# A flow-update block on one NeuronCore: three reduced-precision products for its 3x3 convolution, ScalarE's transposed input ahead of two x copies, and the maximum's subtraction on GpSimd

## Chip, cores and metric

One Trainium2 chip, one core. The metric is device time in microseconds (us) for one execution of the program, the median of several; lower is better. Inputs are drawn from a fixed seed, and the output is compared with a float32 reference.

## What is computed

`x` is 4 images of 64 channels and 256x256 pixels. From the mean over channels come slope and direction (a Sobel filter), from these 8 flow logits per pixel, and three rounds refine them: softmax over the 8, a 3x3 convolution of 16 channels (the weights and the first logits) to 32, a 1x1 convolution back to 8. The final weights make two maps that scale two halves of a second 3x3 convolution of `x` itself, and a 1x1 convolution fuses all. Cut to that:

```python
h = lrelu(bn_eval(conv(terrain, tfp_w1, tfp_b1), bn1_g, bn1_b))
flow_pref_logits = conv(h, tfp_w2, tfp_b2)
cur = flow_pref_logits
for _ in range(3):
    w = softmax(cur, axis=1)
    u = concatenate([w, flow_pref_logits], axis=1)
    d = lrelu(bn_eval(conv(u, fuc_w1, fuc_b1, pad=1), bn2_g, bn2_b))
    cur = cur + conv(d, fuc_w2, fuc_b2)
final_fw = softmax(cur, axis=1)
convergence = sigmoid(calculate_inflow(final_fw))
entropy = -sum(final_fw * log(final_fw + 1e-08), axis=1) / log(8.0)
gully, ridge = split(conv(x, carver_w, carver_b, pad=1), 2, axis=1)
fused = conv(concatenate([x, convergence * gully, entropy * ridge], axis=1), fusion_w, fusion_b)
return x + fused
```

## The kernel before, in words

The images are cut into 64 blocks of 16 rows. The program is a list of 591 slots, written out by hand; each engine walks through all slots in order and does in each what the tables at the top of the file give it (`CONV_AT`, `SOFT_AT`, `UPDATE_AT`, `PIECE_AT`, ...). A block's steps lie at fixed distances from slot 8b, so that the work repeats every 8 slots. **Slots are named here by their number modulo 8 (slot 0 to slot 7), and a slot begins with TensorE's convolution product in it.** Eight slots are one period and finish one block. From slot 69 on each slot holds one main tile, 512 pixels by 128 outputs; before that TensorE fills in with two idle products (`keep_warm`). There is no scheduler: an engine that waits holds back all that stands behind it in its own order.

TensorE in a slot (loop at the end of its function): `conv(s)`, the flow convolution's product CP <- WT, K1 (L1054), in f32; `turn(s+1)`, four transposes of the next tile's input into TP (L1100), which wait until GpSimd has written the rows (`rows_done`) and ScalarE has read the last TP; transposes or a hidden layer into HP; `main(m)`, 14 products in f32r (the reduced float32 of the matrix engine), first PX (L1112), then nine L1118, three L1120, L1121 and L1122; and in slots 2, 5 and 7 `second_layers` (L1068, L1064), which wait for ScalarE.

ScalarE in a slot: KT <- HP (L739, after slots 2, 5 and 7), three copies of a piece of x (XL L763, XH L764, XS L767; six of eight slots), SU, which the trace calls SZ, from PX (L774), WT <- TP for the next slot's convolution (L780), a hidden layer HD (L708), LC <- CP (L796, in slots 0 and 3) or the leaky ReLU of D (L801), and in slots 1, 3, 4 and 6 the exponential of E (L805).

VectorE in a slot: T and PX from the last main tile (L896, L899), the softmax's sum SM and its reciprocal (L908, L909, the slot after an exponential), D <- CP (L918), new logits (L929, L945), the output tile XO <- PX, SZ (L955), and in slots 1, 3, 4 and 6 the maximum (L969) and E <- CUR or LE minus it (L971).

GpSimd in a slot: a step of the next band's mean (L597, L606, L611), the softmax's product E <- E, MX (L623), its own half of the x piece (XH L649, XL L651, XS L654), then `rows` (L580, L582, L586, L590), which copies weights into the convolution's row tiles and waits between two copies for the halo, neighbours' columns that SyncE's queue moves by DMA.

```python
            for s in S.slots():
                conv(s)
                turn(s + 1)
                ...
                if s in S.hp:
                    hp(S.hp[s])
                m = S.tile_at(s)
                if m is not None:
                    main(m)
                elif s < MAIN_AT:
                    keep_warm()
                if s in S.group:
                    second_layers(s)
```

Of the kernel before, what the change touches and what calls it, by code (L numbers as in the profile page):

```python
# [7 lines left out]
f32 = mybir.dt.float32  # L8
# [5 lines left out]
P = 128  # L14
C = 64
# [55 lines left out]
def shifted(view, pattern, offset=0):  # L71
    return bass.AP(view.tensor, view.offset + offset, [list(view.ap[0])] + pattern)
# [114 lines left out]
def program(nc, B, x, vec, tfp1, w2p, mask, fuc1, fuc2, carver, wfgr, wfx, ident, ce, out):  # L187
# [3 lines left out]
    with ctx:  # L191
        def sb(name, shape, dt=f32):
            return ctx.enter_context(nc.sbuf_tensor(name, shape, dt))
# [4 lines left out]
        def sem(name):  # L198
            return ctx.enter_context(nc.semaphore(name))
# [10 lines left out]
        K1 = sb("K1", [P, 2, P])  # L210
# [31 lines left out]
        WT = sb("WT", [P, 2, BANK])  # L242
# [26 lines left out]
        MT = CBf[0:QPX * PARTS, 2048:2048 + 4 * P].rearrange("p (k m) -> p k m", k=4)  # L269
        LCf = LC[:].rearrange("p g n -> p (g n)")  # L270
# [28 lines left out]
        wt_made = sem("wt_made")  # L299
        conv_made = sem("conv_made")  # L300
# [60 lines left out]
        def by_pixel(t):  # L361
            return t.rearrange("p c (h k) -> p c h k", k=FL)
# [168 lines left out]
        def _(pool):  # L531
# [12 lines left out]

            w1, w1h, w1l = (W1[:, n * C:n * C + C] for n in range(3))
# [81 lines left out]
            for s in S.slots():  # L627
# [49 lines left out]
        def _(act):  # L677
            for dst, src in [(VEC[:], vec), (ID[:], ident), (MK, mask), (CW, carver), (WF, wfgr), (WFX, wfx),
                             (W2P[:], w2p), (K1[:], fuc1), (K2[:], fuc2)]:
                act.dma_start(dst, src).then_inc(weights_loaded, 16)  # L680
# [70 lines left out]
            for s in S.slots():  # L751
# [3 lines left out]
                if piece is not None:  # L755
                    b, q = piece
                    if q % 3 == 0:
                        act.wait_ge(x_loaded[q // 3], x_count[b, q // 3])
                    if b > 0:
                        act.wait_ge(sums_made, (b - 1) * TPB + PIECE_FREE[q] + 1)  # L760
                    lines = slice(q * PSL, q * PSL + PSL)
                    above = max(1, q * PSL)
                    nc.scalar.activation(XL[C:P, lines], XF[:, lines], ACT.Copy).then_inc(hi_made, 1)  # L763
                    nc.scalar.activation(XH[C:P, above - 1:q * PSL + PSL - 1], XF[:, above:q * PSL + PSL],  # L764
                                         ACT.Copy).then_inc(hi_made, 1)
                    low = slice(max(2, q * PSL), q * PSL + PSL)
                    nc.scalar.activation(XS[C:P, low.start - 2:low.stop - 2], XF[:, low, 1:1 + W],  # L767
                                         ACT.Copy).then_inc(hi_made, 1)
# [6 lines left out]
                if s + 1 in S.conv:  # L775
                    n = S.conv_no[S.conv[s + 1]]
                    act.wait_ge(turned, n)
                    if n > 2:
                        act.wait_ge(conv_made, n - 2)
                    nc.scalar.activation(WT[:, n % 2], TP[:], ACT.Copy).then_inc(wt_made, 1)  # L780
# [49 lines left out]
        def _(dve):  # L830
# [54 lines left out]
            for s in S.slots():  # L885
# [34 lines left out]

                b = S.block_at(s, LOGITS_AT)
# [35 lines left out]
                if s in S.soft:  # L957
                    r, b = S.soft[s]
                    n = S.soft_no[r, b]
                    e, mx = E[:, n % 2], MX[:, n % 2]  # L960
                    if r == 0:
                        dve.wait_ge(lw_made, b + 1)
                        src = by_pixel(LE[:])
                    else:
                        dve.wait_ge(updated, update_no[r, b])
                        src = by_pixel(cur(b))
                    if n > 2:
                        dve.wait_ge(rows_done[S.soft_order[n - 3][0]], S.soft_order[n - 3][1] + 1)
                    c.step(nc.vector.tensor_reduce(mx.rearrange("p (c h) -> p c h", c=2), src, AXX, ALU.max))  # L969
                    over = shifted(mx, [[CR, 2], [1, CR], [0, FL]])  # L970
                    nc.vector.tensor_tensor(by_pixel(e), src, over, ALU.subtract).then_inc(exp_in, 1)  # L971
# [28 lines left out]
        def _(pe):  # L1000
# [45 lines left out]
            def conv(s):  # L1046
                tile = S.conv.get(s)
                if tile is None:
                    return
                n = S.conv_no[tile]  # L1050
                pe.wait_ge(wt_made, n)
                if n > 1:
                    pe.wait_ge(cp_read, n - 1)
                nc.tensor.matmul(CP[:], K1[:, 1 if tile[0] == "lc" else 0, :], WT[:, n % 2], start=True,  # L1054
                                 stop=True).then_inc(conv_made, 1)
# [31 lines left out]
            def turn(s):  # L1087
# [120 lines left out]
```

## Time and profile before

| | |
|---|---|
| median of 3 runs | 3202.48 us (3200.68 to 3206.9) |
| the profiled execution | 3195.51 us, span 3193.7 us |
| TensorE matmul busy | 2992.8 us, 94% |
| VectorE, ScalarE, GpSimd busy | 2266.4, 2327.0, 2217.4 us (71%, 73%, 69%) |
| the chain that ended last, by engine | PE 67%, ACT 11%, POOL 9%, issue 5%, DVE 3%, DMA 2% |
| mean granted TensorE clock | 0.988 of full speed |

PE is TensorE, DVE VectorE, ACT ScalarE, POOL GpSimd, SP SyncE. A line number is one of the kernel before. Matmuls overlap, so their cost in sequence is read from one start to the next, not from their duration. "Idle before, <- X" names what the engine waited for.

### The profile page before, as it was taken

To read this page: it belongs to the slowest core of one execution; us is meant where nothing else is said; L and a number is where in the kernel's file an instruction comes from. 1 tells how busy PE (TensorE), PEld (TensorE's weight loads), DVE (VectorE), ACT (ScalarE), POOL (GpSimd) and SP (SyncE) were. 2 spreads that over 40 slices of the span, in tenths; PEclk is the share of its full clock that TensorE was granted. 3 is DMA by queue.
4 is the path that set the end of the run, shared out by engine and by line. 5 is a ranking of instruction groups with operands and counts; after the bars stand their busy time and mean duration, and the time that the engine had idled before them with its cause. 6 is when DMAs were issued, how large, how long until landed. Compare 5 with 4: busy or idle time off the path is not lost.

```text
span 3193.7 us, 46844 instructions
## 1 busy us (share of the span) xinstructions
PE 2992.8 (94%) x13658; PEld 2061.4 (65%) x13658; DVE 2266.4 (71%) x3933; ACT 2327.0 (73%) x3951; POOL 2217.4 (69%) x3264
## 2 busy tenths in 40 slices
PE   1677999999999999999999999999999999999998
PEld 1334666666666666666666666666666666666676
DVE  5134777777777777777777777777777777777776
ACT  1356777778778777777777787777778777877664
POOL 3646777777777778677777777777776566656664
PEclk9799999999999999999999999999999999999999
DMA  5313555555555555555555555555554544554565
GB/s 152 104 52 90 132 135 131 124 131 137 136 120 135 137 130 127 134 131 137 132 130 124 132 137 140 123 133 131 131 116 101 121 102 110 116 117 106 115 140 108
DMA packets 282444, 394.35 MB, mean 123 GB/s; under 512 B 32416, under 2 KB 257296, under 8 KB 257520
## 3 DMA queue, kind: packets, MB, share of 16 engines
q1 hardware_dynamic: 280800, 388.82, 52.3%
q8 instruction: 113, 1.85, 0.3%
q10 hardware_dynamic: 1392, 2.55, 0.3%
q14 instruction: 139, 1.14, 0.1%
HBM read 278.84 MB, written 69.21 MB: 109 GB/s over the span
## 4 chain that ended last, share of the span: by engine, by line
PE 67%; ACT 11%; POOL 9%; issue 5%; DVE 3%; DMA 2%; SPq 2%; ACTq 0%; POOLq 0%; DVEq 0%
PE PP L1118 25%; PE CP L1054 10%; PE PP L1120 8%; PE TP L1100 5%; PE HP L1068 4%; PE PX L1112 3%; PE PP L1122 3%; PE PP L1121 3%; POOL XL L651 2%; ACT XS L767 2%; ACT XL L763 2%; PE HP L1064 1%; ACT SZ L774 1%; PE OP L1084 1%; ACT XH L764 1%
## 5 line engine op out<-in xcount | busy, mean ns | idle before, releaser
L1118 PE MATMUL PP<-XL,WA 128*128 128x512 f32 x4608 | 1167.1, 398 | 0.0
L1118 PEld LDWEIGHTS PP<-XL,WA 128*128 128x128 f32 x4608 | 874.7, 190 | 197.4 <-issue 1.0
L651 POOL TENSOR_TENSOR XL<-XO,XH 64x774 fp32r<-64x774 f32 x384 | 710.7, 1851 | 30.8
L623 POOL TENSOR_TENSOR E<-E,MX 128x256 f32<-128x256 f32 x256 | 162.3, 634 | 713.6 <-DVE MX L909 712.9
L1054 PE MATMUL CP<-WT,K 128*128 128x512 f32 x1024 | 555.3, 624 | 29.0 <-ACT LC L796 22.7
L896 DVE SCALAR_TENSOR_TENSOR T<-PP,cbias,CB 128x512 f32<-128x512 f32 x512 | 380.7, 744 | 273.7 <-PE PP L1122 273.0
L955 DVE TENSOR_TENSOR XO<-PX,SZ 64x512 f32<-64x512 f32 x512 | 350.2, 684 | 264.2 <-ACT SZ L774 258.3
L774 ACT ACTIVATE SZ<-PX 64x512 f32<-64x512 f32 x512 | 304.7, 595 | 296.6 <-DVE PX L899 289.6
L1120 PE MATMUL PP<-XH,WB 128*128 128x512 f32 x1536 | 444.5, 397 | 0.0
L899 DVE SCALAR_TENSOR_TENSOR PX<-PX,VEC,T 128x512 f32<-128x512 f32 x512 | 388.6, 759 | 18.1
L780 ACT ACTIVATE WT<-TP 128x512 f32<-128x512 f32 x512 | 306.3, 598 | 69.8 <-PE TP L1100 58.2
L1120 PEld LDWEIGHTS PP<-XH,WB 128*128 128x128 f32 x1536 | 290.9, 189 | 70.6
L649 POOL CAST XH<-XO 64x774 fp32r<-64x774 f32 x384 | 316.8, 825 | 27.3 <-PE PP L1122 25.7
L1100 PEld LDWEIGHTS TP<-ID,WW 128*128 128x128 f32 x1536 | 192.1, 142 | 221.3 <-issue 220.6
L763 ACT ACTIVATE XL<-XO 64x774 fp32r<-64x774 f32 x384 | 326.2, 849 | 9.7
L1054 PEld LDWEIGHTS CP<-WT,K 128*128 128x128 f32 x1024 | 171.8, 189 | 245.0 <-issue 211.0
L918 DVE SCALAR_TENSOR_TENSOR D<-CP,GB,LC 128x512 f32<-128x512 f32 x384 | 264.7, 689 | 79.2 <-PE CP L1054 78.1
L654 POOL CAST XS<-XO 64x768 fp32r<-64x768 f32 (+1 forms) x384 | 315.4, 821 | 0.0
L764 ACT ACTIVATE XH<-XO 64x774 fp32r<-64x774 f32 (+1 forms) x384 | 305.7, 796 | 0.0
L739 ACT ACTIVATE KT<-HP,VEC 128x512 f32<-128x512 f32 (+1 forms) x194 | 132.9, 685 | 225.6 <-PE HP L1068 180.9
L767 ACT ACTIVATE XS<-XO 64x768 fp32r<-64x768 f32 (+1 forms) x384 | 290.5, 756 | 0.0
L801 ACT ACTIVATE D<-D 128x512 f32<-128x512 f32 x384 | 241.1, 628 | 10.8 <-DVE D L918 2.4
(150 smaller groups left out, 4476.0 us busy)
## 6 DMA issues: line engine op xcount, KB each, us to landing
CB<-ce_maps SPq DMA_DIRECT2D x256, 512.0 KB, 6.6
XO<-in_x SPq DMA_DIRECT2D x120, 576.0 KB, 5.8
out<-XO SPq DMA_DIRECT2D x128, 512.0 KB, 4.4
XC<-in_x SPq DMA_DIRECT2D x112, 512.0 KB, 3.9
HW<-E SPq DMA_DIRECT2D x512, 56.0 KB, 1.9
HW<-E SPq DMA_DIRECT2D x512, 7.5 KB, 2.0
HL<-LE SPq DMA_DIRECT2D x128, 56.0 KB, 1.9
LC<-in_x SPq DMA_DIRECT2D x5, 1024.0 KB, 15.5
```

The lines of the kernel that those rows point to most:

```text
L651: nc.gpsimd.tensor_tensor(XL[0:C, lines], XF[:, lines], XH[0:C, lines].bitcast(f32), ALU.subtract).then_inc(lo_made, 1)
L763: nc.scalar.activation(XL[C:P, lines], XF[:, lines], ACT.Copy).then_inc(hi_made, 1)
L764: nc.scalar.activation(XH[C:P, above - 1:q * PSL + PSL - 1], XF[:, above:q * PSL + PSL], ACT.Copy).then_inc(hi_made, 1)
L767: nc.scalar.activation(XS[C:P, low.start - 2:low.stop - 2], XF[:, low, 1:1 + W], ACT.Copy).then_inc(hi_made, 1)
L774: nc.scalar.activation(SU[:, m % 2], PX[m % 2][C:P, :], ACT.Copy).then_inc(upper_read, 1)
L896: nc.vector.scalar_tensor_tensor(T[:], PP[m % 2][:], cbias[:], maps, ALU.add, ALU.mult).then_inc(scaled, 1)
L899: nc.vector.scalar_tensor_tensor(PX[m % 2][:], PX[m % 2][:], VEC[:, 6:7], T[:], ALU.add, ALU.add).then_inc(summed, 1)
L955: nc.vector.tensor_tensor(dst, PX[m % 2][0:C, :], SU[:, m % 2], ALU.add).then_inc(done, 1)
L1054: nc.tensor.matmul(CP[:], K1[:, 1 if tile[0] == "lc" else 0, :], WT[:, n % 2], start=True, stop=True).then_inc(conv_made, 1)
L1100: last = nc.tensor.transpose(TP[:, w * P:w * P + P], src, ID[:])
L1118: nc.tensor.matmul(acc[:], WA[:, tap], XL[:, o + dr:o + dr + 2, dc:dc + W], start=(tap == 0), stop=False)
L1120: nc.tensor.matmul(acc[:], WB[:, dc], XH[:, o:o + 2, dc:dc + W], start=False, stop=False)
```

## The change

The flow convolution's product is made of three f32r products that are added in CP: high weights times high input, low weights times high input, high weights times low input. WT, which ScalarE copies from TP, becomes the high part, and VectorE makes the low part WL = TP - WT behind D in each slot with a convolution. The third product waits for WL, and so do the next transposes into TP. The weights are split once, by two GpSimd instructions at the start. ScalarE's WT copy and SU move ahead of the XH and XS copies of the same slot. The subtraction E = CUR - MX leaves VectorE for GpSimd, where it stands behind the slot's x piece and rows, and waits for the maximum. The last line makes room in SBUF for WL.

```diff
-        K1 = sb("K1", [P, 2, P])
+        K1 = sb("K1", [P, 2, P], f32r)
+        K1L = sb("K1L", [P, 2, P], f32r)
-        WT = sb("WT", [P, 2, BANK])
+        WT = sb("WT", [P, 2, BANK], f32r)
+        WL = sb("WL", [P, 2, BANK], f32r)
...
+            c.step(nc.gpsimd.tensor_copy(K1[:], K1F))
+            c.step(nc.gpsimd.tensor_tensor(K1L[:], K1F, K1[:].bitcast(f32), ALU.subtract))
...
+                if s in S.soft:
+                    r, b = S.soft[s]
+                    n = S.soft_no[r, b]
+                    e, mx = E[:, n % 2], MX[:, n % 2]
+                    src = by_pixel(LE[:]) if r == 0 else by_pixel(cur(b))
+                    over = shifted(mx, [[CR, 2], [1, CR], [0, FL]])
+                    if n > 2:
+                        pool.wait_ge(rows_done[S.soft_order[n - 3][0]], S.soft_order[n - 3][1] + 1)
+                    pool.wait_ge(max_made, n)
+                    nc.gpsimd.tensor_tensor(by_pixel(e), src, over, ALU.subtract).then_inc(exp_in, 1)
...
                     nc.scalar.activation(XL[C:P, lines], XF[:, lines], ACT.Copy).then_inc(hi_made, 1)
-                    nc.scalar.activation(XH[C:P, above - 1:q * PSL + PSL - 1], ...
-                    nc.scalar.activation(XS[C:P, low.start - 2:low.stop - 2], ...
+                if s + 1 in S.conv:
+                    n = S.conv_no[S.conv[s + 1]]
+                    act.wait_ge(turned, n)
+                    if n > 2:
+                        act.wait_ge(conv_made, n - 2)
+                    nc.scalar.activation(WT[:, n % 2], TP[:], ACT.Copy).then_inc(wt_made, 1)
                 m = S.tile_at(s - 1)
                 if m is not None:
...
                     nc.scalar.activation(SU[:, m % 2], PX[m % 2][C:P, :], ACT.Copy).then_inc(upper_read, 1)
-                if s + 1 in S.conv:
...
+                if piece is not None:
...
+                    nc.scalar.activation(XH[C:P, above - 1:q * PSL + PSL - 1], ...
+                    nc.scalar.activation(XS[C:P, low.start - 2:low.stop - 2], ...
...
+                if s + 1 in S.conv:
+                    n = S.conv_no[S.conv[s + 1]]
+                    dve.wait_ge(wt_made, n)
+                    if n > 2:
+                        dve.wait_ge(conv_made, n - 2)
+                    nc.vector.tensor_tensor(WL[:, n % 2], TP[:], WT[:, n % 2].bitcast(f32), ALU.subtract).then_inc(wl_made, 1)
...
-                    c.step(nc.vector.tensor_reduce(mx.rearrange("p (c h) -> p c h", c=2), src, AXX, ALU.max))
-                    over = shifted(mx, [[CR, 2], [1, CR], [0, FL]])
-                    nc.vector.tensor_tensor(by_pixel(e), src, over, ALU.subtract).then_inc(exp_in, 1)
+                    nc.vector.tensor_reduce(mx.rearrange("p (c h) -> p c h", c=2), src, AXX, ALU.max).then_inc(max_made, 1)
...
-                nc.tensor.matmul(CP[:], K1[:, 1 if tile[0] == "lc" else 0, :], WT[:, n % 2], start=True,
-                                 stop=True).then_inc(conv_made, 1)
+                nc.tensor.matmul(CP[:], K1[:, part], WT[:, n % 2], start=True, stop=False)
+                nc.tensor.matmul(CP[:], K1L[:, part], WT[:, n % 2], start=False, stop=False)
+                pe.wait_ge(wl_made, n)
+                nc.tensor.matmul(CP[:], K1[:, part], WL[:, n % 2], start=False, stop=True).then_inc(conv_made, 1)
...
                 if n > 1:
                     pe.wait_ge(wt_made, n - 1)
+                    pe.wait_ge(wl_made, n - 1)
...
-    nc = bacc.Bacc("TRN2", target_bir_lowering=False, num_devices=1)
+    nc = bacc.Bacc("TRN2", target_bir_lowering=False, num_devices=1, dynamic_dma_scratch_size=8192)
```

The order of instructions at the places that the prediction speaks of. ScalarE in slot 3, where the next slot's convolution waits for LC; before:

```order
L739 ACTIVATE KT<-HP,VEC 128x512
L763 ACTIVATE XL<-XO 64x774
L764 ACTIVATE XH<-XO 64x774
L767 ACTIVATE XS<-XO 64x768
L774 ACTIVATE SZ<-PX 64x512
L780 ACTIVATE WT<-TP 128x512
L708 ACTIVATE HD<-HP,GB 128x512
L796 ACTIVATE LC<-CP,GB 128x512
L805 ACTIVATE E<-E 128x256
```

ScalarE in slot 3, now:

```order
L756 ACTIVATE KT<-HP,VEC 128x512
L779 ACTIVATE XL<-XO 64x774
L785 ACTIVATE WT<-TP 128x512
L791 ACTIVATE SZ<-PX 64x512
L794 ACTIVATE XH<-XO 64x774
L797 ACTIVATE XS<-XO 64x768
L725 ACTIVATE HD<-HP,GB 128x512
L814 ACTIVATE LC<-CP,GB 128x512
L823 ACTIVATE E<-E 128x256
```

WT and SZ have moved up past XH and XS; the same nine instructions stand there, and HD, LC and E keep their places at the end.

GpSimd from slot 4's softmax product to the first row copy of slot 5, before:

```order
L623 TENSOR_TENSOR E<-E,MX 128x256
L649 CAST XH<-XO 64x774
L651 TENSOR_TENSOR XL<-XO,XH 64x774
L654 CAST XS<-XO 64x768
L606 TENSOR_TENSOR PART<-XC 128x256
L623 TENSOR_TENSOR E<-E,MX 128x256
L580 COPY WW<-E 128x2x16x8
```

GpSimd at the same place, now:

```order
L630 TENSOR_TENSOR E<-E,MX 128x256
L656 CAST XH<-XO 64x774
L658 TENSOR_TENSOR XL<-XO,XH 64x774
L661 CAST XS<-XO 64x768
L682 TENSOR_TENSOR E<-CUR,MX 128x256
L613 TENSOR_TENSOR PART<-XC 128x256
L630 TENSOR_TENSOR E<-E,MX 128x256
L587 COPY WW<-E 128x2x16x8
```

The subtraction (L682) has come in behind the three instructions of the x piece and ahead of slot 5's step of the mean (PART).

## Rows read from the trace of the kernel before

**Rows 1.** Busy time by stretch: us, then PE, PEld, DVE, ACT, POOL, clock, DMA.
```profile
200.00:300.00 100.00, 75.09 (x325) 39.45 (x325) 45.67 (x93) 61.08 (x112) 54.40 (x114) 0.93 0.26 69
1500.00:2000.00 500.00, 492.85 (x2270) 340.34 (x2270) 375.96 (x650) 388.76 (x662) 376.62 (x554) 1.00 0.57 132
2500.00:3000.00 500.00, 494.44 (x2274) 345.34 (x2271) 376.03 (x658) 383.70 (x644) 314.57 (x472) 1.00 0.51 113
```
**Rows 2.** Timeline of TensorE, parts of slots 2 and 4: start, us, line, count.
```profile
1503.06 2.26 PE L1118 MATMUL PP<-XL,WA 128*128 128x512 f32 x9
1505.15 0.87 PE L1120 MATMUL PP<-XH,WB 128*128 128x512 f32 x3
...
1518.17 1.02 PE L1054 MATMUL CP<-WT,K 128*128 128x512 f32 x2
...
1519.03 0.60 PE L1100 MATMUL TP<-ID,WW 128*128 128x128 f32 x4
```
**Rows 3.** Groups, 1100 to 2500 us: busy us, mean ns, idle before.
```profile
L1118 PE MATMUL PP<-XL,WA 128*128 128x512 f32 x2171 | 550.8, 398 | 0.0
L623 POOL TENSOR_TENSOR E<-E,MX 128x256 f32<-128x256 f32 x121 | 76.7, 634 | 320.8 <-DVE MX L909 320.5
L918 DVE SCALAR_TENSOR_TENSOR D<-CP,GB,LC 128x512 f32<-128x512 f32 x181 | 123.9, 685 | 15.0 <-PE CP L1054 14.8
L971 DVE TENSOR_TENSOR E<-CUR,MX 128x256 f32<-128x256 f32 x91 | 71.8, 789 | 3.1
```
**Rows 4.** The chain that ended last, in order of time, slot 3 into slot 4.
```profile
1508.25 0.77 ACT XL L763
...
1512.48 0.68 ACT LC L796
1513.30 1.10 PE CP L1054 x2
```
**Rows 5.** Timeline of all engines, slots 4 and 5.
```profile
1515.51 0.63 POOL L623 TENSOR_TENSOR E<-E,MX 128x256 f32<-128x256 f32 x1 [4.88 <-DVE MX L909]
...
1517.63 1.48 DVE L971 TENSOR_TENSOR E<-CUR,MX 128x256 f32<-128x256 f32 x1
...
1518.78 1.01 POOL L654 CAST XS<-XO 64x768 fp32r<-64x768 f32 x1
...
1519.15 0.42 ACT L805 ACTIVATE E<-E 128x256 f32<-128x256 f32 x1 [1.58 <-DVE E L971]
...
1520.60 0.60 ACT L774 ACTIVATE SZ<-PX 64x512 f32<-64x512 f32 x1 [1.04 <-DVE PX L899]
...
1522.38 0.63 ACT L801 ACTIVATE D<-D 128x512 f32<-128x512 f32 x1
...
1523.34 1.05 PE L1068 MATMUL HP<-D,K 128*32 128x512 f32 x4
```
**Rows 6.** Timeline, slot 7 (its start) to slot 2.
```profile
1529.81 1.02 PE L1054 MATMUL CP<-WT,K 128*128 128x512 f32 x2
...
1532.34 0.64 POOL L623 TENSOR_TENSOR E<-E,MX 128x256 f32<-128x256 f32 x1 [3.38 <-DVE MX L909]
...
1547.11 0.21 POOL L590 COPY LW<-LW 128x32 f32<-128x32 f32 x1
...
1547.63 0.60 PE L1100 MATMUL TP<-ID,LW 128*128 128x128 f32 x4
```
**Rows 7.** The line L597 (a step of the mean) from 2200 us on: durations, first and last start.
```profile
L597 POOL TENSOR_TENSOR XC<-XC x6: 1267/1285/1299, 2207.8 to 2325.5; 128x512 f32<-128x512 f32 x6
```
**Rows 8.** Timeline ahead of the main tiles, slots 1 and 2, and the first main slot.
```profile
205.16 0.41 ACT L805 ACTIVATE E<-E 128x256 f32<-128x256 f32 x1
...
205.72 0.21 POOL L590 COPY LW<-LW 128x32 f32<-128x32 f32 x1
...
311.90 1.12 PE L1054 MATMUL CP<-WT,K 128*128 128x512 f32 x2 [1.18 <-ACT WT L780]
```
**Rows 9.** Timeline of GpSimd at the start.
```profile
80.49 0.64 POOL L673 TENSOR_TENSOR FP<-FEAT,FP 128x64 fp32r<-128x64 f32 x2 [21.25 <-ACT FP L823]
```

More of the change, by code:

```diff
@@ L269, in program @@
         MT = CBf[0:QPX * PARTS, 2048:2048 + 4 * P].rearrange("p (k m) -> p k m", k=4)
+        K1F = CBf[:, 2560:2560 + 2 * P].rearrange("p (v m) -> p v m", v=2)
         LCf = LC[:].rearrange("p g n -> p (g n)")
@@ L299, in program @@
         wt_made = sem("wt_made")
+        wl_made = sem("wl_made")
         conv_made = sem("conv_made")
@@ L678, in _ @@
             for dst, src in [(VEC[:], vec), (ID[:], ident), (MK, mask), (CW, carver), (WF, wfgr), (WFX, wfx),
-                             (W2P[:], w2p), (K1[:], fuc1), (K2[:], fuc2)]:
+                             (W2P[:], w2p), (K1F, fuc1), (K2[:], fuc2)]:
                 act.dma_start(dst, src).then_inc(weights_loaded, 16)
@@ L761, in _ @@
                     lines = slice(q * PSL, q * PSL + PSL)
-                    above = max(1, q * PSL)
                     nc.scalar.activation(XL[C:P, lines], XF[:, lines], ACT.Copy).then_inc(hi_made, 1)
[L764 to L768, printed above, removed]
+                if s + 1 in S.conv:
[4 more added lines that the diff above has]
+                    nc.scalar.activation(WT[:, n % 2], TP[:], ACT.Copy).then_inc(wt_made, 1)
                 m = S.tile_at(s - 1)
@@ L774, in _ @@
                     nc.scalar.activation(SU[:, m % 2], PX[m % 2][C:P, :], ACT.Copy).then_inc(upper_read, 1)
-                if s + 1 in S.conv:
[L776 to L780, printed above, removed]
+                if piece is not None:
+                    above = max(1, q * PSL)
+                    nc.scalar.activation(XH[C:P, above - 1:q * PSL + PSL - 1], XF[:, above:q * PSL + PSL],
+                                         ACT.Copy).then_inc(hi_made, 1)
+                    low = slice(max(2, q * PSL), q * PSL + PSL)
+                    nc.scalar.activation(XS[C:P, low.start - 2:low.stop - 2], XF[:, low, 1:1 + W],
+                                         ACT.Copy).then_inc(hi_made, 1)
                 if s in S.hp:
@@ L959, in _ @@
                     n = S.soft_no[r, b]
-                    e, mx = E[:, n % 2], MX[:, n % 2]
+                    mx = MX[:, n % 2]
                     if r == 0:
@@ L1050, in conv @@
                 n = S.conv_no[tile]
+                part = 1 if tile[0] == "lc" else 0
                 pe.wait_ge(wt_made, n)
```

## The prediction

> **What bounds the kernel now.** I read the busy times by stretch first. From the first main slot at 311.9 us [rows 8] on, TensorE is busy 98.6 to 98.9% of the time, the other three 63 to 78% [rows 1]; between 200 and 300 us it is busy 75%, and the waits from engine to engine set the pace. So the main stage is bound by TensorE's own order, and time leaves it only if TensorE's work shrinks and nobody takes the place. That stage has 483 of the 512 convolution slots, 60.4 periods; a slot takes 1400 us / (2171 / 9) = 5.80 us, a period 46.4 [rows 3]. Second comes the chain that ended last: between slots 3 and 4 it leaves TensorE and runs down ScalarE from XL to LC, and CP starts 0.14 us after LC ends (1512.48 + 0.68 to 1513.30) [rows 4]. There ScalarE is the bound already. Third, the waits of single places, in the timeline: GpSimd from slot 7 to slot 2 stands idle until 1532.34, then works to 1547.32, and TensorE's transposes of these rows start at 1547.63 [rows 6]. That stretch has 0.17 us to spare (1547.63 - 1547.32 - 0.14).
>
> **The product, which is the gain.** Nine f32r products take 1505.15 - 1503.06 = 2.09 us, 0.232 each; the f32 product takes 1519.03 - 1518.17 = 0.86 to the transposes behind it [rows 2]. Three of the first are 0.70. Saved: 0.16 us for each of 512, 84 us if TensorE sets the time everywhere, 1.28 us a period.
>
> By the Trainium skill ("FP8 and Floating Point Precision", TensorE Precision Notes) a true float32 product is four passes through the array and a reduced one a single pass, which would make the f32 product 4 x 0.232 = 0.93 us and the gain 0.23 each, 119 us. The row says 0.86, and the sum goes by it.
>
> **WL, on VectorE.** 512 more instructions that read one operand from PSUM and one from SBUF; nearest is D, 0.685 us [rows 3]. They cost 351 us of VectorE and stand behind D, ahead of the logits, XO and the maximum. Who waits: the third product, one slot later. The shortest slot is slot 4, 1518.17 - 1513.30 = 4.87 us [rows 2, 4]. In it the transposes end about 1.5 us after the start, WT takes 0.6 and WL 0.69; behind D, and behind the softmax sum where there is one, WL ends some 3.5 us into the slot. I cost it at nothing; what hides it is the rest of the main tile. If VectorE came later than that, each microsecond would stand on the path. In slot 7 no subtraction leaves VectorE, so it ends 0.7 us later there and catches up by slot 2; TensorE needs T and XO only two tiles later.
>
> **E's subtraction, off VectorE.** It took 0.789 us [rows 3], 1.48 in slot 4 [rows 5]; 256 times, some 190 us of VectorE go. On GpSimd the nearest row is the product of the same shape, 0.634 [rows 3]: 162 us. GpSimd is not full, but it works in order, so what counts is where the subtraction stands.
>
> **ScalarE's order.** The same instructions, no new ones. WT comes earlier by two copies, SZ too; XH and XS come 1.2 us later, and the tiles that read them are two slots or more away. LC still stands behind all of them: XL to LC is the same sum. Slot 3 therefore keeps its length, and **its 0.16 us is lost** [rows 4].
>
> **Slots 4 and 5.** GpSimd's x piece ends at 1518.78 + 1.01 = 1519.79, or up to 0.2 earlier (an estimate) if VectorE's 1.48 us instruction beside it had held it up; the subtraction ends at 1520.2 to 1520.4, the exponential, which began at 1519.15, ends at 1520.65 to 1520.85 instead of 1519.57. Then WT, SZ and HD take what lies today between SZ and D, 1522.38 - 1520.60 = 1.78, and D 0.63: D ends at 1523.05 to 1523.25, and L1068 can start 0.14 later, at 1523.2 to 1523.4. It starts at 1523.34 today [rows 5]; TensorE alone would be there at 1523.02. Of 0.32 us, 0 to 0.15 is left; I take **0.05**.
>
> **Slot 6.** GpSimd is free when the maximum is done there, since it waits 3.38 us afterwards [rows 6]; the full **0.16**.
>
> **Slots 7, 0, 1 to the transposes of slot 2.** Now 1547.63 - 1529.81 = 17.82 us [rows 6]; TensorE alone would need 4 x 0.16 less, 17.18. GpSimd starts 2.53 us into slot 7, when VectorE has made the reciprocal, works 14.98 without a pause, and TensorE follows 0.14 later: 17.65, or 0.2 less if VectorE's subtraction in slot 1 had held it up. Gain 0.17 to 0.37; I take **0.25**. Slot 1's own subtraction comes behind the rows and delays only the exponential.
>
> **Sum of the main stage.** 0.05 + 0.16 + 0.25 = 0.46 us a period while the mean is being added, which ends at 2325.5 [rows 7], (2325.5 - 311.9) / 46.4 = 43.4 periods: 20.0 us. GpSimd's busy share falls from 75 to 63% afterwards [rows 1], and I let its stretch go: 0.05 + 0.16 + 0.64 = 0.85 for 17 periods, 14.5 us.
>
> **Ahead of the main tiles.** 29 convolutions save 4.6 us. But there GpSimd's rows wait for the halo's DMAs, and the subtraction stands behind them: in slot 1 the exponential starts at 205.16 and the rows end at 205.93, so it moves to 205.93 + 0.63, 1.4 us later [rows 8], and D behind it. I estimate 1.0 more for the other three rounds together; 2.4 us in five periods is 12. Net loss **8 us**, between a gain of 5 and a loss of 17 (if every round loses as much).
>
> **The rest.** Two GpSimd instructions at the start, 1 to 2 us by the nearest row of that size (0.634), lie ahead of a wait of 21.25 us [rows 9]: nothing. SyncE's halo DMAs of the rounds in slots 1 and 4 are issued up to 0.5 us later, and the rows that need them a slot after. After the last convolution only ScalarE's order changes: 0 to 5 us gained, taken as nothing.
>
> In all 20.0 + 14.5 - 8 = 26 us. The profiled execution took 3195.5 and would take 3169; the median of the runs is 7 us above it, so the forecast is **3176**.
>
> **Rivals.**
> *TensorE gets all.* If the subtraction's absence on VectorE speeds GpSimd's copies more than I allow, neither place in slots 5 and 2 holds: 1.28 - 0.16 (slot 3) = 1.12 us a period, 68 us, less 8: 3142; with slot 3 and the start free as well 3202 - 84 = 3118. For it: only 0.2 to 0.5 us would have to go at each place. Against it: ScalarE's chain in slot 3 has the same sum.
> *Late exponentials, slower.* The subtraction behind the 3.5 us x piece passes its whole delay to L1068: 1520.35 - 1519.15 = 1.2 less the 0.19 to spare at L1068 (1523.34 - 0.14 - 1523.01) is 1.0 in slot 5, and 0.63 in slot 2. That is 1.63 - 1.28 = 0.35 us a period lost, 21 us, and 8 ahead of the main tiles: **3231**. It decides as soon as both delays together pass 1.28 us, that is when the order WT, SZ, HD leaves ScalarE no idle time to absorb them. For it: ScalarE waits 1.04 us before SZ today in slot 5 [rows 5], and only that can be absorbed. Against it: in slot 2 there is no x piece, and L1068 comes late.
> The Trainium skill ("GPSIMD Engine Reference", Elementwise - side-by-side cycle accounting) says that elementwise work stays on VectorE, GpSimd being about half as fast; that is this rival's direction. The rows have 0.63 against 0.79 in this kernel's company, so the rule's premise doesn't hold here, though its place in the queue may.
> *Nothing.* GpSimd's stretch, ScalarE's chain and the start take back all: 3202, within 0.2%. It needs 26 us more than I charge.
>
> **Chances.** Forecast (3150 to 3195) 0.48, all for TensorE 0.20, nothing 0.14, slower 0.18. Faster by over 0.2% (6.4 us, about what a measurement of this kernel can tell from no change): 0.68; within 0.14; slower 0.18. The range goes from 3120, the gain with hardly a wait, to 3212, which holds the weaker half of the slower case; what lies outside is some 0.16. The forecast's own range is 3150 to 3195.
>
> **What would show it.** CP in three rows, with the transposes 0.70 us after the first; slot 3 as long as before, with TensorE's wait for LC up by 0.16 us; waits of TP for the LW rows, and of L1068 for ScalarE's D, a few tenths each period; VectorE busy 2266 + 351 - 190 = 2430 us, GpSimd 2217 + 162 = 2380. The prediction is wrong if the third product waits for WL, if the transposes start later than 0.8 us after CP, or if the main stage's period falls by more than 0.9 or by less than 0.2 us.

## The result: 7 us faster where 26 were forecast

The changed kernel takes 3195.95 us (median of 20 runs, 3190.6 to 3205.93), the kernel before beside it 3203.11 (20 runs); the ratio is 0.9977, with a 95% interval of 0.997 to 0.9985. The sign is as forecast, and the time lies in the wide range (3120 to 3212), 1 us above the forecast's own (3150 to 3195); the gain is about a quarter of the forecast one.

The start of the convolution's first product in chosen slots shows where it went. Timeline of TensorE, kernel before; slot 69 is in [rows 8], and the rows below are slots 416, 432, 512 and 551 (numbers from the program's start, not modulo 8):

```profile
2325.03 1.12 PE L1054 MATMUL CP<-WT,K 128*128 128x512 f32 x2
...
2421.12 1.12 PE L1054 MATMUL CP<-WT,K 128*128 128x512 f32 x2
...
2875.76 1.13 PE L1054 MATMUL CP<-WT,K 128*128 128x512 f32 x2
...
3069.33 1.02 PE L1054 MATMUL CP<-WT,K 128*128 128x512 f32 x2
```

The same of the changed kernel, slots 69, 416, 432, 512 and 551:

```profile
331.72 0.50 PE L1078 MATMUL CP<-WT,K 128*128 128x512 f32 x1 [0.22 <-ACT WT L785]
...
2325.67 0.50 PE L1078 MATMUL CP<-WT,K 128*128 128x512 f32 x1
...
2421.82 0.50 PE L1078 MATMUL CP<-WT,K 128*128 128x512 f32 x1
...
2867.88 0.50 PE L1078 MATMUL CP<-WT,K 128*128 128x512 f32 x1
...
3065.12 0.39 PE L1078 MATMUL CP<-WT,K 128*128 128x512 f32 x1
```

Each pair of neighbours gives the length of a stretch; the difference between the kernels is a ledger of the two profiled executions (spans 3193.7 and 3190.8 us):

| stretch | before | changed | difference | forecast |
|---|---|---|---|---|
| head, to slot 69 | 311.9 | 331.7 | +19.8 | +8 |
| slots 69 to 416, the mean being added | 2013.1 | 1994.0 | -19.2 | -20.0 |
| slots 416 to 432, the mean's end | 96.1 | 96.2 | +0.1 | in the next |
| slots 432 to 512, ten whole periods | 454.6 | 446.1 | -8.6 | -14.5, to the end |
| slots 512 to 551, the work running out | 193.6 | 197.2 | +3.7 | in the one above |
| after the last convolution | 124.4 | 125.7 | +1.3 | 0 |

The main stage gave what was forecast; the head took back 11.8 us more, and the end of the program had no 17 full periods. The two executions differ by 2.9 us where the medians differ by 7.2, so some 4 us of these losses belong to the executions and not to the kernels. The lines that answer to the earlier ones follow, first busy time by stretch, as in [rows 1]:

```profile
200.00:300.00 100.00, 67.46 (x310) 40.39 (x311) 43.38 (x85) 51.82 (x95) 53.74 (x110) 0.90 0.20 53
1500.00:2000.00 500.00, 485.70 (x2384) 360.89 (x2385) 397.28 (x702) 408.82 (x670) 403.80 (x606) 1.00 0.57 134
```

TensorE is busy 67.5 instead of 75.1% in the head and 97.1 instead of 98.6% in the main stage: part of the work that it saved became waiting. VectorE's busy time in all is 2379 us (2430 forecast), GpSimd's 2357 (2380).

The product, in the changed kernel's slot 5: the first of the three, and the transposes behind the last.

```profile
1527.63 0.39 PE L1078 MATMUL CP<-WT,K 128*128 128x512 f32 x1
...
1528.33 0.60 PE L1127 MATMUL TP<-ID,WW 128*128 128x128 f32 x4
```

The transposes come 0.70 us after the first product, as forecast, where they came 0.86 after the f32 product [rows 2].

Slot 3, timeline. ScalarE before, from XL on:

```profile
1508.25 0.85 ACT L763 ACTIVATE XL<-XO 64x774 fp32r<-64x774 f32 x1
1509.01 0.83 ACT L764 ACTIVATE XH<-XO 64x774 fp32r<-64x774 f32 x1
1509.75 0.83 ACT L767 ACTIVATE XS<-XO 64x768 fp32r<-64x768 f32 x1
1510.60 0.59 ACT L774 ACTIVATE SZ<-PX 64x512 f32<-64x512 f32 x1
1511.22 0.60 ACT L780 ACTIVATE WT<-TP 128x512 f32<-128x512 f32 x1
1511.71 0.77 ACT L708 ACTIVATE HD<-HP,GB 128x512 f32<-128x512 f32 x1
```

The changed kernel's, with TensorE's next product:

```profile
1517.63 0.85 ACT L779 ACTIVATE XL<-XO 64x774 fp32r<-64x774 f32 x1
1518.50 0.60 ACT L785 ACTIVATE WT<-TP 128x512 fp32r<-128x512 f32 x1
1519.13 0.60 ACT L791 ACTIVATE SZ<-PX 64x512 f32<-64x512 f32 x1
1519.75 0.85 ACT L794 ACTIVATE XH<-XO 64x774 fp32r<-64x774 f32 x1
1520.50 0.83 ACT L797 ACTIVATE XS<-XO 64x768 fp32r<-64x768 f32 x1
1521.36 0.78 ACT L725 ACTIVATE HD<-HP,GB 128x512 f32<-128x512 f32 x1
1522.03 0.77 ACT L814 ACTIVATE LC<-CP,GB 128x512 f32<-128x512 f32 x1
...
1522.95 0.47 PE L1078 MATMUL CP<-WT,K 128*128 128x512 f32 x1 [0.59 <-ACT LC L814]
```

Starts are to be compared, not durations. XL to HD took 1511.71 - 1508.25 = 3.46 us and takes 1521.36 - 1517.63 = 3.73: the same five instructions ahead of HD cost 0.27 us more. Before, XH starts 0.76 after XL and HD 0.49 after WT, each about 0.1 us ahead of the former's end; now WT starts 0.87 after XL and HD 0.86 after XS, both behind the end. Two such overlaps are gone. The Trainium skill ("ScalarE: Activation LUTs", What ACT_TABLE_LOAD costs) has back-to-back activations overlap by about 93 ns; the trace agrees for XL-XH and XH-XS (0.09 to 0.10) and does not for XL-WT, WT-SZ, SZ-XH and XS-HD, which follow one another with no overlap. Which property of a pair decides was not separated; a change between SBUF and PSUM as the source, which the expectations of e3 and e6 below name, is not the whole of it, since SZ and WT both read PSUM and don't overlap in either order.

Slots 4 and 5 of the changed kernel (slot 4 starts at 1522.95), answering to [rows 5]:

```profile
1528.01 0.82 POOL L661 CAST XS<-XO 64x768 fp32r<-64x768 f32 x1
...
1528.80 0.62 POOL L682 TENSOR_TENSOR E<-CUR,MX 128x256 f32<-128x256 f32 x1
...
1529.45 0.42 ACT L823 ACTIVATE E<-E 128x256 f32<-128x256 f32 x1 [1.60 <-POOL E L682]
...
1531.82 0.62 ACT L819 ACTIVATE D<-D 128x512 f32<-128x512 f32 x1
...
1532.59 1.05 PE L1094 MATMUL HP<-D,K 128*32 128x512 f32 x4
```

The exponential is late as forecast (6.50 us into slot 4; before, 1519.15 - 1513.30 = 5.85), but D is done at 1532.44 (1531.82 + 0.62), and L1094 starts without a wait for it. Slot 7 to slot 2, as [rows 6]: slot 7's start, the last copy of the rows, the transposes.

```profile
1538.89 0.39 PE L1078 MATMUL CP<-WT,K 128*128 128x512 f32 x1
...
1555.99 0.21 POOL L597 COPY LW<-LW 128x32 f32<-128x32 f32 x1
...
1556.34 0.63 PE L1127 MATMUL TP<-ID,LW 128*128 128x128 f32 x4
```

1556.34 - 1538.89 = 17.45 us instead of 17.82.

### The profile page after: what moved, and what is told of

Same layout as the page of the kernel before. It is cut to its first block, busy times and chain, and to the rows that moved or that the text cites. A ratio compares the mean times of both kernels' runs of the same rounds, so it can differ in the third digit from the quotient of the medians.

```text
span 3190.8 us, 49145 instructions
## 1 busy us (share of the span) xinstructions
PE 2938.7 (92%) x14170; PEld 2164.8 (68%) x14170; DVE 2379.0 (75%) x4189; ACT 2415.8 (76%) x3951; POOL 2356.7 (74%) x3522
## 4 chain that ended last, share of the span: by engine, by line
PE 48%; POOL 24%; ACT 10%; issue 7%; DVE 6%; SPq 2%; DMA 2%; ACTq 0%; POOLq 0%; DVEq 0%
PE PP L1145 18%; POOL XL L658 7%; PE PP L1147 6%; PE TP L1127 4%; PE HP L1094 4%; POOL XH L656 3%; POOL XS L661 3%; PE CP L1078 2%; PE PX L1139 2%; POOL XC L604 2%; PE PP L1149 2%; PE PP L1148 2%; PE CP L1079 2%; PE CP L1081 2%; POOL E L630 1%
## 5 line engine op out<-in xcount | busy, mean ns | idle before, releaser
L944 DVE TENSOR_TENSOR WL<-TP,WT 128x512 fp32r<-128x512 f32 x512 | 350.5, 685 | 214.6 <-ACT WT L785 213.8
L785 ACT ACTIVATE WT<-TP 128x512 fp32r<-128x512 f32 x512 | 305.0, 596 | 134.0 <-PE TP L1127 126.7
L794 ACT ACTIVATE XH<-XO 64x774 fp32r<-64x774 f32 (+1 forms) x384 | 312.7, 814 | 9.3
L682 POOL TENSOR_TENSOR E<-CUR,MX 128x256 f32<-128x256 f32 x192 | 120.9, 630 | 239.5 <-DVE MX L994 239.5
L661 POOL CAST XS<-XO 64x768 fp32r<-64x768 f32 (+1 forms) x384 | 296.3, 772 | 0.0
L1078 PE MATMUL CP<-WT,K 128*128 128x512 f32 x512 | 230.9, 451 | 54.4 <-ACT LC L814 49.3
L1078 PEld LDWEIGHTS CP<-WT,K 128*128 128x128 f32 x512 | 96.6, 189 | 262.9 <-issue 240.6
```

Of the source, the lines that this page charges most:

```text
L661: nc.gpsimd.tensor_copy(XS[0:C, low.start - 2:low.stop - 2], XF[:, low, 0:W]).then_inc(lo_made, 1)
L944: nc.vector.tensor_tensor(WL[:, n % 2], TP[:], WT[:, n % 2].bitcast(f32), ALU.subtract).then_inc(wl_made, 1)
L1078: nc.tensor.matmul(CP[:], K1[:, part], WT[:, n % 2], start=True, stop=False)
```

## The experiments

Twelve kernels. Each ratio is to the kernel before on the same chip: e5 to e8 and e12 ran on one where that takes 3205.03 to 3206.6 us, the other experiments on one where it takes 3201.68 to 3204.36, so across the two groups the ratios are the fairer comparison. "Main from" is the start of slot 69 in the profiled execution, "69 to 416" and "512 to 551" the lengths of these stretches.

| kernel | us | ratio (interval) | main from | 69 to 416 | 512 to 551 |
|---|---|---|---|---|---|
| before | 3203 | 1 | 311.9 | 2013.1 | 193.6 |
| changed | 3195.95 | 0.9977 (0.997 to 0.9985) | 331.7 | 1994.0 | 197.2 |
| e1 subtraction on VectorE in the head | 3179.53 | 0.9931 (0.9919 to 0.9944) | 320.2 | 1992.7 | 195.0 |
| e2 subtraction on VectorE | 3182.45 | 0.9941 (0.9929 to 0.9954) | 321.7 | 2004.2 | 191.1 |
| e3 ScalarE's old order | 3511.1 | 1.096 (1.0945 to 1.0975) | 333.9 | 2227.3 | 213.9 |
| e4 products alone | 3560.89 | 1.1115 (1.11 to 1.113) | 321.1 | 2280.4 | 213.6 |
| e5 subtraction alone | 3209.43 | 1.0013 (1.0004 to 1.0021) | 329.2 | 2007.8 | 197.3 |
| e6 order alone | 3208.47 | 1.0015 (1.0005 to 1.0025) | 315.5 | 2019.0 | 194.4 |
| e7 no low part | 3185.3 | 0.9936 (0.9923 to 0.9949) | 324.7 | 1991.9 | 196.9 |
| e8 LC early | 3189.2 | 0.9946 (0.9931 to 0.9961) | 332.5 | 1992.0 | 194.2 |
| e9 e1 and e8 | 3176.85 | 0.9918 (0.9906 to 0.9931) | 321.2 | 1991.7 | 196.6 |
| e10 e9, slot 4's subtraction on VectorE | 3139.41 | 0.9801 (0.9788 to 0.9815) | 322.5 | 1964.7 | 189.0 |
| e11 old order, no low part | 3176.65 | 0.9919 (0.9905 to 0.9934) | 323.1 | 1989.4 | 195.3 |
| e12 e10 without the early LC | 3175.19 | 0.9898 (0.9882 to 0.9915) | 324.9 | 1990.7 | 190.7 |

**e1: the subtraction in the head.** GpSimd subtracts only from slot 69 on, VectorE ahead of it.

```diff
-                if s in S.soft:
+                if s in S.soft and s >= MAIN_AT:
...
                     nc.vector.tensor_reduce(mx.rearrange("p (c h) -> p c h", c=2), src, AXX, ALU.max).then_inc(max_made, 1)
+                    if s < MAIN_AT:
+                        dve.wait_ge(max_made, n)
+                        over = shifted(mx, [[CR, 2], [1, CR], [0, FL]])
+                        nc.vector.tensor_tensor(by_pixel(E[:, n % 2]), src, over, ALU.subtract).then_inc(exp_in, 1)
```

> The subtraction goes back to VectorE in the slots ahead of the main stage (numbers below 69), GpSimd keeps it from there on. Theory A, the subtraction standing in GpSimd's queue behind row copies that wait for halo transfers is what lengthened the head by 19.8 us: the main stage begins near 315 instead of 331.7, and the time is about 16 us under the changed kernel's, 3176 to 3186. Theory B, it is the low part WL, one more link from transposes to convolution in a stage where each link is waited for: the main stage still begins near 331, the time stays within 3193 to 3198. The main stage's periods are 46.04 and 45.2 us as in the changed kernel by both.

The main stage begins 11.5 us earlier, at 320.2 and not near 315, and the time is as theory A said. Waits between the first convolution and slot 69, changed kernel (us in total, times, longest):

```profile
DVE SM L926 <- ACT E L823: 50.7, 19, 13.3
...
ACT E L823 <- POOL E L682: 33.9, 16, 5.5
```

and of e1:

```profile
DVE SM L926 <- ACT E L823: 26.4, 19, 15.0
...
ACT E L823 <- DVE E L998: 16.4, 15, 2.4
```

Nineteen exponentials are waited for by the softmax sum behind them. With GpSimd's subtraction that costs 50.7 us, with VectorE's 26.4; before the change it was 32.2 us. Not all of theory A's 16 us came, since 8.3 us of the head stay without the move.

The first subtraction of all (slot number 9) shows the delay. Maximum, subtraction and exponential in the changed kernel:

```profile
93.63 0.42 DVE L994 TENSOR_REDUCE MX<-LE 128x32 f32<-128x256 f32 x1
...
99.08 0.63 POOL L682 TENSOR_TENSOR E<-LE,MX 128x256 f32<-128x256 f32 x1
...
99.74 0.42 ACT L823 ACTIVATE E<-E 128x256 f32<-128x256 f32 x1 [3.05 <-POOL E L682]
```

and maximum and subtraction in e1:

```profile
91.62 0.42 DVE L994 TENSOR_REDUCE MX<-LE 128x32 f32<-128x256 f32 x1
...
92.08 0.43 DVE L998 TENSOR_TENSOR E<-LE,MX 128x256 f32<-128x256 f32 x1
```

On GpSimd the subtraction stands 5 us behind its maximum, not only behind row copies but also behind a step of the mean. The 11.5 us are from one execution of each kernel. e1, e2 and e12 have the same instructions ahead of slot 69 and begin it at 320.2, 321.7 and 324.9 us; most of this scatter is there before any subtraction, since GpSimd's first FP step, at 80.49 before the change [rows 9], comes at 79.31, 83.33 and 85.38 in them. Counted from that step, slot 69 begins 231.4 us later before the change, 249.9 in the changed kernel and 248.9 in e8, but 238.4 to 240.9 in e1, e2, e9, e10 and e12, where VectorE subtracts in the head. So the subtraction costs the head 8 to 11.5 us.

**e2: the subtraction on VectorE throughout.** As e1, with `False` for `s >= MAIN_AT` and `True` for `s < MAIN_AT`.

> The subtraction is on VectorE in all slots; three products and ScalarE's new order stay. Theory A: the head is won back (main stage near 315), and the main stage pays for four more VectorE instructions of 0.79 us in a period, where slots 4 and 5 find their exponentials later: 0.15 to 0.35 us a period, 9 to 21 us in all, so 3186 to 3200. Rival: the moved subtraction never mattered in the main stage, the periods stay within 0.1 us of 46.04 and 45.2, and the time is that of the first experiment, near 3180. Theory B (WL makes the head long): the head stays at 331 and the time is 3196 to 3215.

Slots 69 to 416 take 11.5 us longer than e1's, 0.27 a period, in the size that theory A gave: there the move pays. It pays elsewhere than the theory said: slots 4 and 5 keep 4.72 and 5.94 us, while on the mean slots 0, 2 and 7 are 0.13 to 0.23 longer and slot 6 is 0.26 shorter. Slots 512 to 551 take 3.9 us less, so the total misses its interval on the low side. The whole move, head, main stage and end, costs: e2 is at 0.9941, the changed kernel at 0.9977.

**e3: ScalarE's old order, with the low part and the move.** XH and XS stand behind XL again, WT behind SU.

```diff
                     nc.scalar.activation(XL[C:P, lines], XF[:, lines], ACT.Copy).then_inc(hi_made, 1)
-                if s + 1 in S.conv:
...
-                    nc.scalar.activation(WT[:, n % 2], TP[:], ACT.Copy).then_inc(wt_made, 1)
...
+                if s + 1 in S.conv:
...
+                    nc.scalar.activation(WT[:, n % 2], TP[:], ACT.Copy).then_inc(wt_made, 1)
```

> ScalarE's order of before (all three x copies, then SU, then the transposed input), with three products and the subtraction on GpSimd. Theory: slot 3 is held by ScalarE's nine instructions, whose sum the new order made 0.27 us longer by two more changes between SBUF and PSUM as the source; the old order gives that back, slot 3 falls from 6.17 to about 5.9 us, 67 times, and the time is 10 to 18 us lower, 3178 to 3186. Rival: with the old order the transposed input comes 2 us later in the six slots with a piece, VectorE stands behind it with WL, and its sum and maximum run late: slots 4 to 7 grow by 0.1 to 0.4 us each and the time is 3205 or more.

The rival, and far beyond its size: 315 us more than the changed kernel. Slot 3 did fall, to 5.89 us, but slots 4 and 5 take 5.94 and 6.86 us instead of 4.72 and 5.95, slot 7 7.8 instead of 6.2. Timeline of e3, slot 3 into slot 5:

```profile
1659.73 0.60 ACT L797 ACTIVATE WT<-TP 128x512 fp32r<-128x512 f32 x1
...
1660.36 0.69 DVE L943 TENSOR_TENSOR WL<-TP,WT 128x512 fp32r<-128x512 f32 x1 [3.72 <-ACT WT L797]
...
1662.46 0.42 DVE L993 TENSOR_REDUCE MX<-CUR 128x32 f32<-128x256 f32 x1
...
1663.03 0.64 POOL L682 TENSOR_TENSOR E<-CUR,MX 128x256 f32<-128x256 f32 x1 [4.26 <-DVE MX L993]
...
1663.70 0.42 ACT L822 ACTIVATE E<-E 128x256 f32<-128x256 f32 x1 [2.03 <-POOL E L682]
...
1667.11 0.60 ACT L797 ACTIVATE WT<-TP 128x512 fp32r<-128x512 f32 x1
...
1667.76 0.50 PE L1077 MATMUL CP<-WT,K 128*128 128x512 f32 x1 [1.09 <-ACT WT L797]
```

It is a ring: a late WT holds VectorE at WL, so the maximum is late, then the subtraction, then the exponential, and the next slot's WT stands behind this exponential and three copies of x on ScalarE. VectorE waits at WL for 342.9 us between 1100 and 2500 us, against 87.7 in the changed kernel.

**e4: three products alone.** The edits of e2 and e3 together.

> The three products alone: subtraction on VectorE, ScalarE's order as before the change. Theory: the head is as before or up to 4 us longer (WL's 0.7 us in some turns), the convolution gives 0.16 us in those slots that TensorE bounds, but VectorE's WL waits for a transposed input that comes late, with the maximum, the subtraction and the output add queued behind it: between 3185 and 3215, nearest to the time before, 3200. Rival, only the products count: eight times 0.16 in 67 periods, 3203 - 86 = 3117 to 3150.

Far outside both: 358 us slower than before. The three products with their low part are a loss without ScalarE's new order, whichever engine subtracts.

**e11: the old order without WL.** e3 and e7 (below) together.

> ScalarE's old order with three products and the subtraction on GpSimd, and without WL: the third product reads WT again, so the low part of the input is left out. Theory: what cost 315 us under the old order is WL alone, since VectorE stands at it until the late transposed input comes, with the logits, XO and the maximum queued behind; without it slot 3 keeps 5.89 us, slots 4, 5 and 7 have 4.7, 5.95 and 6.0 again, and the time is 3170 to 3185, below the same kernel with the new order (3185). Rival: the two more products or the maximum's path over GpSimd need the early transposed input themselves; then at least half of the loss stays, above 3330.

The loss is gone to the last part, so it was WL's wait, not the two more products. Slot 3 is at 5.90 us again.

**e5 and e6: the subtraction alone, and the order alone,** on the kernel before.

> The subtraction on GpSimd alone, on the kernel before (one product, ScalarE's old order). Theory: in the head it costs what its undoing gave, 11 to 12 us (main stage at 323 or later), in the main stage it gives 0.1 to 0.3 us a period, 6 to 12 us in all: between 3199 and 3210. Rival: without WL in VectorE's queue the subtraction was not late there, so the main stage gives nothing or loses with GpSimd's row copies: 3212 to 3225.

> ScalarE's new order alone, on the kernel before (one product, subtraction on VectorE). Theory: the order gives nothing by itself, since TensorE's transposes and not the transposed input are waited for, and its two more changes of source memory make slot 3 about 0.27 us longer, 67 times: 3203 + 10 to 18, so 3210 to 3222. Rival: the transposed input that is ready earlier also frees the transposes' bank earlier, and slots with a piece win back what slot 3 loses: 3195 to 3206.

Both slightly slower. e5: the main stage begins 17.3 us later (15.2 counted from the FP step), where 11 to 12 were expected; slots 69 to 416 give 5.3 us, and the time lies in its interval. e6: the head grows by 3.6 us, which was not expected, and slot 3 takes 6.17 us with this edit alone, so its 0.27 us are the order's; the slots around it win back half, since 69 to 416 grow by 5.9 us where 43.4 times 0.27 would be 11.7. The time is 1.5 us under its interval.

**e7: no low part.** VectorE makes no WL, and the third product reads WT, so the low part of the input is missing from the output.

```diff
-                    nc.vector.tensor_tensor(WL[:, n % 2], TP[:], WT[:, n % 2].bitcast(f32), ALU.subtract).then_inc(wl_made, 1)
...
-                pe.wait_ge(wl_made, n)
-                nc.tensor.matmul(CP[:], K1[:, part], WL[:, n % 2], start=False, stop=True).then_inc(conv_made, 1)
+                nc.tensor.matmul(CP[:], K1[:, part], WT[:, n % 2], start=False, stop=True).then_inc(conv_made, 1)
```

> The changed kernel without the low part WL: the third product reads WT again, so the low part of the input is left out and TensorE's work stays. Theory: in the main stage WL lies beside other work and its removal gives under 0.1 us a period; in the head it is one link of 0.7 us and what is left of the head's loss (8 us) goes with it: 3184 to 3192. Rival: VectorE with WL in its queue delays the maximum and thereby subtraction, exponential and norm in the main stage too: the periods fall by 0.2 us or more, 3170 to 3182.

As the theory: 7.0 us in the head, 2.1 us in 43 periods.

**e8: LC early.** In slots 0 and 3 ScalarE reads CP straight behind WT.

```diff
                     nc.scalar.activation(WT[:, n % 2], TP[:], ACT.Copy).then_inc(wt_made, 1)
+                if s in S.conv and S.conv[s][0] == "lc":
...
+                    nc.scalar.activation(LC[:, (2 * b + g) % 8], CP[:], ACT.Identity, bias=GB[:, 3:4],
+                                         scale=GB[:, 2:3]).then_inc(cp_read, 1)
```

> In the changed kernel ScalarE reads the convolution of the logits (LC, slots 0 and 3) right behind the transposed input, ahead of SU, XH, XS and HD, instead of behind them. Theory: slot 3 is long because TensorE waits 0.59 us for LC, the eighth of ScalarE's nine instructions there; with LC fourth, slot 3 falls from 6.17 to 5.6 to 5.75 us and ScalarE's lag is taken up in slots 4 and 5: 0.4 to 0.55 us in each of 67 periods, 27 to 37 us, 3159 to 3170. Rival: ScalarE's nine instructions in slot 3 and seven in slot 4 are a sum that the order does not change, so the wait comes back in slot 4 or 5 through the transposed input or D: 3190 to 3198.

Slot 3 falls to 5.42 us, more than expected, and slot 5 grows from 5.95 to 6.70: the rival, with a time 0.8 us under its interval. Its timeline, slots 4 and 5:

```profile
1528.46 0.62 POOL L682 TENSOR_TENSOR E<-CUR,MX 128x256 f32<-128x256 f32 x1
...
1529.11 0.42 ACT L825 ACTIVATE E<-E 128x256 f32<-128x256 f32 x1 [1.95 <-POOL E L682]
...
1531.48 0.62 ACT L821 ACTIVATE D<-D 128x512 f32<-128x512 f32 x1
...
1532.24 1.05 PE L1096 MATMUL HP<-D,K 128*32 128x512 f32 x4 [0.70 <-ACT D L821]
```

TensorE now comes early and waits for D, which stands behind the exponential of slot 4, which waits 1.95 us for a subtraction that stands behind GpSimd's x piece. The wait for LC had hidden this. The total is 7 us under the changed kernel's (10 by the ratios, 0.9946 against 0.9977), but slots 69 to 416 gave only 2.0 of it and slots 512 to 551 3.0, little more than that stretch scatters: the changed kernel and e1 have the same instructions there and take 197.2 and 195.0.

**e9: e1 and e8 together.**

> The first experiment (subtraction on VectorE ahead of the main stage) and the early LC together. If the two gains lie in different stretches and add, 3179.5 - 7 = 3170 to 3175, with slot 3 at 5.42, slot 5 at 6.70 and the main stage from 320. If they overlap: 3178 to 3182.

Between the two cases: over e1 the early LC gives 2.7 us, not 7, and the two intervals overlap.

**e10: slot 4's subtraction back on VectorE, too.** As e9, with the round of slot 4 (r = 3) excepted.

```diff
-                if s in S.soft and s >= MAIN_AT:
+                if s in S.soft and s >= MAIN_AT and S.soft[s][0] != 3:
...
-                    if s < MAIN_AT:
+                    if s < MAIN_AT or r == 3:
```

> As the kernel with both, and the subtraction of the round in slot 4 stays on VectorE in the main stage too; GpSimd keeps those of slots 1, 3 and 6. Theory: with LC early, what is late next is the exponential of slot 4, whose subtraction stands behind GpSimd's x piece until 1.97 us into slot 5; ScalarE waits 1.91 us for it and D of slot 5 comes 0.67 us after TensorE is ready. On VectorE the subtraction is done 0.9 us into slot 5, D is ready in time, slot 5 falls from 6.70 to 5.95 to 6.05 while slot 3 keeps 5.42: 0.65 to 0.75 us in each of 60 periods, 39 to 45 us, 3125 to 3135. Rival: the wait moves on, VectorE is late by the 0.79 us it takes over (slot 5 or 7 grow by as much): 3165 to 3175.

Slot 3 keeps 5.42 us, slot 5 falls to 6.05, and a period is 45.18 us between slots 200 and 420 (45.88 in the changed kernel). This kernel takes 2.0% less time than the one before and 1.8% less than the changed one. The total is 4 us above its interval, since e9, its base, came in at 3177 and not at 3170 to 3175; the gain over e9 is 37 us where 39 to 45 were expected. Its slot 5:

```profile
1501.72 0.42 ACT L825 ACTIVATE E<-E 128x256 f32<-128x256 f32 x1 [0.88 <-DVE E L1000]
...
1504.47 0.62 ACT L821 ACTIVATE D<-D 128x512 f32<-128x512 f32 x1
```

The exponential comes 1.56 us into slot 5 (its start is 1500.16) instead of 2.63, and D before TensorE asks for it.

**e12: the same without the early LC.**

> The control for the last kernel: the subtraction of slot 4's round on VectorE as there, but LC in its place of the changed kernel, seventh behind HD. Theory, the two edits pay only together: slot 5 is at TensorE's own 5.95 us already, so an earlier exponential has nothing to give, and slot 3 stays at 6.17 us with its wait for LC: 3176 to 3183, as the first experiment. Rival: the earlier exponential alone takes ScalarE's lag away and slot 3 shortens with it, 3138 to 3160.

Slots 3 and 5 stay at 6.17 and 5.95 us, as the theory said, and the time is 0.8 us under its interval; what it gains over e1 is mostly in slots 512 to 551 (190.7 against 195.0). So over e1 the early LC alone gives 3 to 4 us, slot 4's subtraction alone 4 to 11, the two together 40 to 42 (the first of each pair from the times, the second from the ratios): each alone uncovers or leaves the other's wait.

## Right and wrong, step by step

*The product.* Right: the transposes follow after 0.70 us, and slots 4, 5 and 6 are 0.14 to 0.17 us shorter on the mean of slots 72 to 420. The prediction's estimate from the four passes of the Trainium skill ("FP8 and Floating Point Precision", TensorE Precision Notes) would have made it 0.23; the measured gain agrees with the row, not with that estimate.

*WL at nothing.* Right in the main stage (2.1 us in 43 periods, e7), and only because of ScalarE's order, which the prediction did not name as its condition: without it WL costs more than 300 us (e3 against the changed kernel, and against e11). Wrong in the head, where it costs 7.0 (5.8 counted from the FP step), and where the third product's weight load waits for WL 15 times, 4.9 us in all; the prediction had named that wait as a sign of being wrong.

*Slot 3 keeps its length.* Wrong: 0.27 us longer. "XL to LC is the same sum" failed, since instructions on ScalarE don't cost the same behind every neighbour. TensorE's waits for LC between 1100 and 2500 us went from 0.16 to 0.58 us each, where 0.16 more was forecast.

*Slots 4 and 5, 0.05 us.* Wrong the other way: 0.17 each. TensorE starts slot 4 later because of its longer wait for LC, the other engines have not waited with it, and the XS cast takes 0.82 us for 1.01, as the prediction allowed. So GpSimd's piece ends 5.88 us into slot 4 instead of 6.49 (1528.83 - 1522.95; 1519.79 - 1513.30), and D is in time. Slots 3 to 5 together gave 0.08 where 0.05 was forecast, by luck, as two errors cancel. e8 shows what joins them: the wait that leaves slot 3 comes back in slot 5.

*Slots 6 and 7 to 2.* Right: 0.14 on the mean for 0.16, and 0.37 in the period shown, 0.25 on the mean of slots 72 to 420, for 0.25.

*After the mean.* The period was right, 45.46 us before and 44.61 in the changed kernel, 0.86 for 0.85. The number of periods was not, the second step that failed: 17 were counted, and ten lie between slots 432 and 512. Around them the mean's last steps and the running out of the work set the time, and they gave 0.1 and 3.7 us back. The length of the end goes with the subtraction: with three products and the new order it takes 194 to 197 us where GpSimd has all four rounds, and 189 to 191 in e2, e10 and e12, where at least slot 4's is VectorE's; with one product, 197.3 in e5 against 193.6.

*The head, the step that failed most.* The mechanism was right, the late exponential of a subtraction that stands behind GpSimd's other work. Its size was not: the net loss was put at 8 us, with 2.4 us a period as an estimate from one late exponential. Measured are 19.8 (18.5 counted from the FP step): 8 to 11.5 by the subtraction (e1 and the kernels beside it), 6 to 7 by WL (e7), which the prediction left out there, and the new order has a share (3.6 alone, e6). These are not additive: e5 loses 17.3 by the subtraction alone. The bound of 17 was a slip too: four rounds at 1.4 us in five periods are 28, less 4.6 is 23, which holds the measured loss.

The terms: 11.8 us missed in the head, 0.8 in the first 43 periods, 9.7 from slot 416 to 551, 1.3 behind it: 23.6 in all, between the forecast -26.5 and the -2.9 of the profiled executions.

*The rivals.* *Nothing* came nearest: it needed 26 us more than was charged, and 23.6 came, half of it at the start, which it named, the rest at the end, which it did not. Late exponentials cost time at the start and, to judge by the lengths of the end, there too; in slot 5 the wait for LC hid one (e8). The Trainium skill's rule ("GPSIMD Engine Reference", 3.1 Elementwise) has GpSimd at about half of VectorE's speed. The prediction held 0.63 us on GpSimd against 0.79 on VectorE and said that the premise fails, but 0.79 is a mean of two kinds. The subtraction before and after, between 1100 and 2500 us, with least, median and longest duration in ns:

```profile
L971 DVE TENSOR_TENSOR E<-CUR,MX x91: 424/426/1505, 1100.7 to 2494.1; 128x256 f32<-128x256 f32 x91
...
L682 POOL TENSOR_TENSOR E<-CUR,MX x92: 621/630/636, 1109.0 to 2494.9; 128x256 f32<-128x256 f32 x92
```

On VectorE those that ran beside an idle GpSimd took 0.42 to 0.43 us, and the long ones ran beside its x piece. So VectorE undisturbed takes 0.43 us, GpSimd 1.5 times that, and the rule's direction holds. Its advice holds for all four rounds at once, since e2 is faster than the changed kernel, but not for each: e1 gains 0.27 us a period by GpSimd's subtraction in the main stage, and e10, the fastest, leaves three rounds there. The place in the queue, not the 0.2 us, makes the difference.

*Open.* What decides whether two instructions of ScalarE overlap, which of GpSimd's waits makes the subtraction late where the work runs out, and why the four subtractions gain 0.27 us a period in the main stage.

## What to carry to other kernels

Cost an edit apart for the filling, the steady and the emptying part of a pipeline: the same move gained 0.27 us a period where main tiles covered its delay, and lost some 10 us at the start where nothing did. Before an instruction is put on an in-order queue, follow who waits behind it until the path comes back to what it waits for: WL was nearly free in the main stage or cost some 300 us by where ScalarE's copy stood. When a wait that ended last is removed and the time stays, look for the next one at the same engine a slot later and remove both; LC and slot 4's subtraction gave 3 to 4 and 4 to 11 us apart and 40 together.

## What was not expected of the hardware

ScalarE's copies and scaled activations overlap their neighbour by 0.09 to 0.11 us in some pairs and not at all in others, so a reordering alone cost 0.27 us in a slot of 5.9. VectorE's subtraction of two SBUF tiles took 0.43 us beside an idle GpSimd and up to 1.5 beside GpSimd's x piece, so a mean of it says little of either engine's speed. And the granted clock between the first convolution and slot 69 is 0.84 of full speed in the changed kernel and 0.89 before, a mean of stretches at 2.4 and at 1.2 GHz; TensorE is idle there for 73 of 225 us and for 66 of 211. Whether the slower clock lengthens the head is not shown: e2 and e12 have the same instructions there at 0.88 and 0.85, and take 217.5 and 218.1 us.
